# Weight loads begun ahead of their stages, key-tile sums on GpSimd in a cross attention, and a 32-wide self attention without GpSimd

**Profile.** The page is one execution under the profiler, slowest core; times in us unless marked ns, Lnnn a source line. Parts: engine busy times, 40 slices in busy tenths (PEclk is TensorE's granted clock), DMA queues, the critical chain, the costliest instruction groups (busy, mean ns, idle before and its releaser), DMA issues. The chain is left out here.

```text
span 2531.6 us, 45399 instructions
## 1 busy us (share of the span) xinstructions
PE 1952.1 (77%) x17125; PEld 1062.2 (42%) x17125; DVE 1258.9 (50%) x2694; ACT 945.4 (37%) x1346; POOL 379.4 (15%) x312
## 2 busy tenths in 40 slices
PE   2862466888898728987898487438999999998498
PEld 1541243232233414653456255323555445554365
DVE  2752267787878233336633377254444444452322
ACT  1530143265656432220254134122444444444133
POOL 2110112000000000004543034101111011100100
PEclk8985578588879859998999667655999999999699
DMA  5417923132221001101000100011211121110010
GB/s 175 112 36 212 295 56 80 29 79 60 71 70 48 14 0 50 37 12 55 1 2 1 34 1 2 25 29 46 47 45 34 38 47 45 34 36 2 17 34 25
DMA packets 170755, 128.82 MB, mean 51 GB/s; under 512 B 22036, under 2 KB 156380, under 8 KB 169948
## 3 DMA queue, kind: packets, MB, share of 16 engines
q1 hardware_dynamic: 170588, 126.50, 18.6%
HBM read 64.94 MB, written 38.68 MB: 41 GB/s over the span
## 5 line engine op out<-in xcount | busy, mean ns | idle before, releaser
L1800 DVE TENSOR_REDUCE ta_mxp<-ps 128x1 f32<-128x401 f32 x512 | 267.1, 570 | 313.6 <-PE ps L1725 313.6
L784 DVE TENSOR_REDUCE ac_mxp<-ps 128x1 f32<-128x401 f32 x512 | 273.6, 567 | 58.3 <-PE ps L631 50.4
L856 ACT ACTIVATE ac_prob<-ps 128x1024 f32<-128x1024 f32 (+1 forms) x208 | 210.0, 1023 | 116.1 <-PE ps L667 114.1
L1822 ACT ACTIVATE ta_prob<-ps 128x2048 f32<-128x2048 f32 (+1 forms) x112 | 196.5, 1755 | 147.4 <-PE ps L1761 147.4
L631 PE MATMUL ps<-ac_kb,ac_qz 50*128 50x401 bf16 x512 | 185.7, 397 | 39.6 <-DVE ac_mxp L784 19.7
L699 PE MATMUL ps<-ac_prob,ac_vs 128*32 128x256 f32 (+1 forms) x1664 | 153.7, 444 | 4.2 <-ACT ac_prob L856 4.1
L1725 PE MATMUL ps<-ta_kb,ta_qb 96*128 96x401 bf16 x512 | 138.5, 354 | 17.8 <-DMA ta_kb<-ta_kh 12.1
L1757 PE MATMUL ps<-qxf,ta_k 32*128 32x256 f32 (+1 forms) x1664 | 133.6, 405 | 10.7 <-ACT ta_shiftT L1840 9.2
L631 PEld LDWEIGHTS ps<-ac_kb,ac_qz 50*128 50x128 bf16 x512 | 48.4, 97 | 207.4 <-DVE ac_mxp L784 175.9
L1777 PE MATMUL ps<-ta_prob,ta_vs 128*32 128x256 f32 (+1 forms) x1664 | 131.5, 388 | 0.0
L1777 PE MATMUL ps<-ta_prob,ones 128*32 128x256 f32 (+1 forms) x1664 | 128.4, 380 | 0.0
(11 more groups left out here) (317 smaller groups left out, 3556.7 us busy)
## 6 DMA issues: line engine op xcount, KB each, us to landing
ta_kb<-ta_kh SPq DMA_DIRECT2D x128, 100.1 KB, 2.2
vc<-c_vt SPq DMA_DIRECT2D x48, 256.0 KB
ac_vs<-vc SPq DMA_DIRECT2D x16, 768.0 KB
ac_kb<-kc SPq DMA_DIRECT2D x32, 200.1 KB, 3.6
ta_kb<-ta_kl SPq DMA_DIRECT2D x64, 100.1 KB, 2.2
v<-p_vt SPq DMA_DIRECT2D x16, 256.0 KB
a_vs<-v SPq DMA_DIRECT2D x32, 128.0 KB
e_wi<-in_e_in SPq DMA_DIRECT2D x8, 512.0 KB, 3.6
```

The lines of the kernel that those rows point to most:

```text
L784: v.tensor_reduce(o, i, AX.X, ALU.max).then_inc(scores_read.s, 1)
L856: a.activation(prob[0:rows, ring, 0:n], banks[0:rows, 0:n], ACT.Exp, scale=scale).then_inc(exp_done.s, 1)
L1800: v.tensor_reduce(mxp[:, qt * G + g, c:c + 1], k.ps[:, turns.bank(slot), 0:401], AX.X, ALU.max).then_inc(scores_read.s, 1)
L1822: a.activation(prob[0:rows, n % 2, :, 0:w], k.ps[0:rows, 2:6, 0:w], ACT.Exp, scale=scale).then_inc(exp_done.s, 1)
```

**Starting point.**

- median of 3 runs: 2521.16 us
- the profiled execution: 2533.43 us
- its span, first to last instruction: 2531.6 us
- TensorE busy, share of the span: 77%
- VectorE, ScalarE, GpSimd busy: 50%, 37%, 15%
- mean granted TensorE clock: 0.837

**Reference program.**

```
x = LN(x + attention(x))            # 16 heads, causal
x = LN(x + self + cross(x, ctx))    # 16 heads of 8; ctx: 4 x 1601 rows, width 64
x = LN(x + sinkhorn_experts(x))     # 8 experts, top 2, plan by 20 Sinkhorn iterations
x = LN(x + rotary_attention(x))     # 16 heads of 64
x = LN(x + two_units(x, ctx))       # unit a1: 32-wide masked self attention, unit a2: cross attention; each with an MLP
x = LN(x + routed_experts(x))       # 8 experts, the best one
```

**Change tried.**

`stage_load` is split where the data are needed later: `stage_begin_load` only issues DMAs, `stage_end_load` only waits. The loads have semaphores of their own. w0 and the context begin at the start, w0 is awaited behind the transposes of x, the context ahead of `stage_context`. w1, wf, a1's weights, the centroids and wc1 begin ahead of the Sinkhorn stage. a2's weights go in four pieces into places of wx that a1 has done with (`SECOND_HOME`), three pieces with b2 behind a1's attention, the fourth at the start of a2. The weight tiles live longer for that, and to make room `stage_wide` and `stage_cross` keep their `sums` in xT, `stage_wide` its `inv` in w1. 

In `stage_narrow` TensorE makes a pass of ones over either key tile, and the division goes to VectorE between the first reduction and the masks; GpSimd has nothing left in the loop. In `stage_cross` GpSimd adds the two key tiles in five of the seven steps (`ADDED`), with two buffers for the sums (z and yT), and TensorE makes one pass of ones over the sum a step later; the probabilities have three buffers. GpSimd's division now comes in step 1 and its halves in step 2 of a group, each behind that step's addition.

```diff
+def stage_begin_load(nc, k, *loads):
+    with nc.Block() as block:
+        @block.sync
+        def _(sp):
+            for got, moves in loads:
+                for dst, src in moves:
+                    sp.dma_start(dst, src).then_inc(k.sems[got].s, 16)
+def stage_end_load(nc, k, got, count):
+    with nc.Block() as block:
+        @block.sync
+        def _(sp):
+            sp.wait_ge(k.sems[got].s, k.sems[got].at(16 * count))
+    k.sems[got].passed(16 * count)
...
 # stage_narrow, TensorE
-                    pe.wait_ge(added.s, added.at(s + 1))
-                    for g in range(G):
-                        ins = pe.matmul(k.ps[head(g), 6, N:2 * N], k.ones[:, 0:D], both[:, s % 2, g, :],
-                                        start=False, stop=True, skip_group_check=True)
+                    for t in range(2):
+                        for g in range(G):
+                            ins = pe.matmul(k.ps[head(g), 6, N:2 * N], k.ones[:, 0:D], prob[:, s % 2, g, t, :],
+                                            start=False, stop=(t == 1), skip_group_check=True)
...
 # stage_narrow, VectorE
+                def divide(s):
+                    v.wait_ge(inverted.s, inverted.at(s + 1))
+                    v.wait_ge(out_read.s, out_read.at(s + 1))
+                    v.tensor_tensor(out[:, s * N:(s + 1) * N], sums[:, s % 2, 0:N], inv[:, s % 2, :],
+                                    ALU.mult).then_inc(divided.s, 1)
+
                 for s in range(-3, NS):
                     if s + 3 < NS:
                         maxima(s + 3, 0)
+                    if s > 0:
+                        divide(s - 1)
                     if 0 <= s + 1 < NS:
                         masks(s + 1)
...
+ADDED = (0, 1, 2, 4, 5)
...
 # stage_cross
-        prob = sb("prob", [P, 2, G, 512])
+        prob = sb("prob", [P, 3, G, 512])
...
-                        for ones in (False, True):
+                        for ones in (False,) if p in ADDED else (False, True):
...
+                    if p - 1 in ADDED:
+                        m = sums_made(s, p - 1)
+                        pe.wait_ge(added.s, added.at(m))
+                        for g in range(G):
+                            ins = pe.matmul(k.ps[32 * g:32 * g + 32, 6, N:2 * N], k.ones[:, 0:32], both[m % 2][:, g * N:(g + 1) * N],
+                                            start=False, stop=False, skip_group_check=True)
...
-                    if n > 1:
-                        a.wait_ge(probs_used.s, probs_used.at(n - 1))
+                    if n > 2:
+                        a.wait_ge(probs_used.s, probs_used.at(n - 2))
+                        a.wait_ge(added.s, added.at(sums_made(*divmod(n - 3, STEPS))))
...
+                def add(s, p):
+                    n, m = s * STEPS + p, sums_made(s, p)
+                    g_.wait_ge(exp_done.s, exp_done.at(n + 1))
+                    if m > 2:
+                        older, at = divmod(m - 3, len(ADDED))
+                        g_.wait_ge(probs_used.s, probs_used.at(older * STEPS + ADDED[at] + 2))
+                    g_.tensor_tensor(both[m % 2].rearrange("p (g n) -> p g n", g=G), prob[:, n % 3, :, 0:N], prob[:, n % 3, :, N:2 * N],
+                                     ALU.add).then_inc(added.s, 1)
+
                 for s in range(-2, NS):
-                    if s + 2 < NS:
-                        halves(s + 2)
-                    if s > 0:
-                        divide(s - 1)
+                    for p in range(STEPS):
+                        if s >= 0 and p in ADDED:
+                            add(s, p)
+                        if p == 1 and s > 0:
+                            divide(s - 1)
+                        if p == 2 and s + 2 < NS:
+                            halves(s + 2)
...
 # decoder
-            stage_load(nc, k, [(w0[:, :], d["w0"]), (wc0[0:CC, :], d["wc0"]), (wc0[CC:P, :], d["wc0"])])
+            stage_begin_load(nc, k, ("got_w0", [(w0[:, :], d["w0"]), (wc0[0:CC, :], d["wc0"]), (wc0[CC:P, :], d["wc0"])]),
+                             ("got_ctx", [(cT0[0:CC, :], d["ctxT"]), (cT0[CC:P, :], d["ctxT"])]))
             stage_transpose(nc, k, k.x, [(k.xT, None, None)])
+            stage_end_load(nc, k, "got_w0", 3)
...
+                stage_begin_load(nc, k, ("got_w1", [(w1[:, :], d["w1"]), (wf[:, :], d["wf"])]),
+                                 ("got_wx1", [(wx[:, :], d["wa1"])]),
+                                 ("got_cent", [(k.col[CC:P, lny:lny + 2], d["col"][0:CC, lny:lny + 2]),
+                                               (cent[:, :], d["cent"]), (wc1[0:CC, :], d["wc1"]),
+                                               (wc1[CC:P, :], d["wc1"])]))
                 stage_logits(nc, k, sub(w0, W0, "gate"), plan, -1.0 / SINK_EPS)
                 stage_sinkhorn(nc, k, plan)
...
+                if unit == "a2":
+                    stage_begin_load(nc, k, ("got_wx2", [(sub(wx, WX, "li1"), sub(d["wa2"], WX, "li3"))]))
...
                         stage_narrow(nc, k, "t" + unit, 32 ** -0.5, qs, ks, vv, oo)
+                        stage_begin_load(nc, k, ("got_wx2", [(sub(wx, WX, SECOND_HOME[n]), sub(d["wa2"], WX, n))
+                                                             for n in ("q", "li1", "li2")] + [(b2[:, :], d["b2"])]))
```

More of the change, by code:

```diff
@@ L1064, in stage_project_rotary, with stage_wide @@
     act.passed(len(vunits))
-def stage_wide(nc, k, name, scale, q, kk, vv, out):
+def stage_wide(nc, k, name, scale, q, kk, vv, spare, out):
     NS, D = B * 8, 64
@@ L1085, in stage_wide @@
         mx = sb("mx", [P, 2, 4])
-        sums = sb("sums", [P, 2, 2 * N])
-        inv = sb("inv", [P, 2, N])
+        sums = k.xT[:, :].rearrange("p (n c) -> p n c", n=2)
+        inv = spare[:, 0:2 * N].rearrange("p (n c) -> p n c", n=2)
         def head(h):
@@ L1305, in stage_narrow @@
         pm = sb("pm", [P, 2, 2, G, P])
-        both = sb("both", [P, 2, G, N])
         onesb = sb("onesb", [P, P], BF16)
@@ L1432, in _ @@
                         split(s + 3)
+                divide(NS - 1)
             @block.scalar
@@ L1464, in _ @@
                         results(s)
[L1466 to L1482, removed]
-                    if s > 0:
-                        divide(s - 1)
-                divide(NS - 1)
     for s_, n_ in ((scores, 2 * NS), (scores_read, 2 * NS), (negmax, NS), (shift_t, NS), (shift_in, NS), (st_ready, NS),
                    (exp_done, NS), (probs_used, NS), (out_read, NS), (logged, NS), (inverted, NS),
-                   (divided, NS), (masked, 2 * NS), (added, NS), (vec, NS)):
+                   (divided, NS), (masked, 2 * NS), (vec, NS)):
         s_.passed(n_)
@@ L1645, in stage_queries, with stage_cross @@
     vec.passed(16)
-def stage_cross(nc, k, name, scale, cT, wk, wv, q, qh, ql, out):
+def stage_cross(nc, k, name, scale, cT, wk, wv, q, qh, ql, both, out):
     NS = B * 4
@@ L1666, in tiles_of, with sums_made @@
         return [t for t in (2 * p, 2 * p + 1) if t < KT_CTX]
+    def sums_made(s, p):
+        return s * len(ADDED) + sum(a <= p for a in ADDED)
     def half(s):
@@ L2459, in row @@
             return sub(k.row, ROW, name)
+        wx = sb_in(whole, "wx", [P, WX_N])
+        wc1 = sb_in(whole, "wc1", [P, WC1_N])
+        cent = sb_in(whole, "cent", [P, E])
+        middle = ExitStack()
+        w1 = sb_in(middle, "w1", [P, W1_N])
+        wf = sb_in(middle, "wf", [32, WF_N])
         with ExitStack() as ctx:
@@ L2487, in decoder @@
                 stage_project(nc, k, "p1", heads, (k.xT, sub(w0, W0, "xv"), row("xv"), v1))
[L2488 to L2492 removed]
+                stage_end_load(nc, k, "got_ctx", 2)
+                stage_context(nc, k, "c0", sub(wc0, WC0, "ck"), sub(wc0, WC0, "cv"), col("xck"),
+                              row("xcv"), kc, vc, cT0, T_CTX)
                 stage_attention(nc, k, "a1", N, 8 ** -0.5, "causal", q1, k1, v1, o1)
@@ L2536, in decoder @@
                 ln = "ln1" if unit == "a1" else "ln2"
-                stage_load(nc, k, [(wx[:, :], d["w" + unit])])
+                place = dict.fromkeys(("q", "k", "v", "li1", "li2", "li3"))
+                place.update({n: n for n in place} if unit == "a1" else SECOND_HOME)
+                if unit == "a2":
+                    stage_begin_load(nc, k, ("got_wx2", [(sub(wx, WX, "li1"), sub(d["wa2"], WX, "li3"))]))
                 stage_norm(nc, k, k.x, k.x, row(ln + "_g"), row(ln + "_b"))
```

54 lines of the change are left out of this document (24 added, 30 removed).

**Forecast.** No single engine was taken to bound the kernel, a row of stages with barriers between. Terms 44 + 28 + 25 = 97 us off the profiled 2533.4 gave 2436, from the median 2521.2 the forecast 2424 us; range 2409 to 2454.

**After the run.** The edit saved 3.7% of the run time.

The changed kernel takes 2431.9 us in the median (2426.1 to 2440.1) against 2520.6 for the one before: a ratio of 0.9634, interval 0.9591 to 0.9676, so 88.7 us less. Run again with five rounds it gave 2429.1 against 2526.0: 0.9607 (0.9575 to 0.9640), 96.9 us less. The forecast was 97.

What follows compares the result with a forecast made beforehand.

Steps and rivals of the forecast that it cites:

- The loads: Load waits in stages where nothing else runs: beginning these loads ahead was to win 44 us.
- the 4.2 us of cover: First projection: fifth unit complete at 37.04, its stores' turn at SyncE only at 41.24, so a late buffer was mostly hidden.
- the 5 us I took: First projection: the context's transfer was to make the first unit's q stores land about 5 us later.
- the 2.7 us behind the first load: Start of the kernel: first load beside the transposes of x, saving 2.7 us; first q store some 2.7 us earlier.
- The cross attention: Last cross attention: GpSimd sums save five passes of ones per group, 32.5 us; after VectorE's losses 28, bounds 20 and 33.
- the negation's price: Cross attention: VectorE's small negation meets GpSimd's sum of step 5; TensorE waits 0.3 to 0.4 us per group, some 5 in all.
- Rival (2): Cross attention: each group's negation waits for a whole addition, 35 us against 32.5 won; 2454 us, chance 0.08.
- The self attention: 32-wide self attention without GpSimd: steps of 5.3 us, 84 us for fifteen against 109.6, a gain of 25.
- A clock above 0.9: 32-wide self attention: sign expected in the profile, granted clock above 0.9 where it was 0.70.
- Rival (1): 32-wide self attention: clock does not recover; 2449 us with nothing won there, 2492 at the lower level throughout; chance 0.18.
- (3): Loads are not hidden, or the context delays the first projection by its whole 17 us; 2468 with none hidden, chance 0.05.
- (4): Cross attention: weightings wait for GpSimd's sums and the clock falls; slower, 2617 us with a third at lower level, chance 0.03.

**Why the prediction was right, and where it wasn't.**

**The loads: 44 forecast.** The stages gave 43.8 (57.25 to 13.49), and the runs with the loads alone 42 by the whole time. The first projection lost 1.4 where I took 1, so the size is nearly right, but by luck: the 4.2 us of cover are a misreading. The row at 36.36 in the earlier trace rows is the last part of the fourth unit; the fifth has its own at 39.48. And the unit that comes late is the third, complete at 33.90 before, with its turn at SyncE some 12 issues behind 28.45, near 34.8 by an estimate from that row: about 0.9 us of cover. The delay was also smaller than the 5 us I took, 2.7 (7.1 for 4.4). Nor did the 2.7 us behind the first load reach the first store whole: the projection began 1.5 us earlier (17.32 for 18.85), and in the first profile the meeting with GpSimd, which I had not thought of, left 0.27 of it. Not in the sum at all was what a separate issue stage does to the clock of the stage behind it, 1.6 us in a1's output.

**The cross attention: 28 forecast.** Measured 24.6 in the first profile, 28.1 to 28.3 in those where the clock rose as early as before. Five passes less and the negation's price make 1.82 us per group in the forecast, 1.88 in the trace; the negation took 0.80 us, and held back it is worth 0.40, where I had 0.3 to 0.4. TensorE waited for no sum. Rival (2), a whole addition of 2.34 us in each group, is out, though only because the negation comes 1.6 us behind the sum's start (1912.92 for 1911.31).

**The self attention: 25 forecast, 31.5 to 32.6 measured.** The mechanism is right: masks at 0.68, steps of 5.27 for 5.3, and GpSimd's company as the cause, by the run that put it back. The term was undersized at its ends. The last interval is 3.84 us and the first two make 14.1, so the fifteen make 81.1 instead of 84; and from the last exponential to the end of the stage it is 6.7 us for 10.1, which I left out. "A clock above 0.9" holds for the steps (1.00), not for the stage with its start (0.88).

Rival (1) did not come about here, but the run with the unused sum is that rival in part: waits of 1.78 us in every second step, clock 0.88. The Trainium skill (TensorE: Matmul & The Clock Gate, "HAM oscillation — how this bites in real kernels") describes waits between bursts of matmuls that bring the clock down; its case waits for DMAs, and longer. The rows here agree in direction, 1.00 with waits of 0.24 us and 0.88 with these. Rivals (3) and (4) are excluded by SyncE's and TensorE's waits above.

**The sum.** Terms of 42, 28 and 32 make 102 by the stages; the two measurements of the whole, 88.7 and 96.9, have intervals of 82 to 103 and 91 to 107. They can't tell 97 from 102, because a1 and ac alone differ by up to 24 us from one execution to the next.

**What to carry to other kernels.**

Before giving GpSimd a sum, look at which VectorE instructions with SBUF operands start while it runs and who waits for them: the same 2.35 us addition cost 0.4 us in a group of 34 in one stage and, in the mean, 1.6 us in a step of 5.3 in another. If only one small instruction is in the way, let GpSimd wait for it: that won 0.40 us per group. A load begun ahead is better issued from a stage that runs anyway, since a stage of its own costs its length and can cost the next stage its clock, and not just ahead of another stage's loads or stores on the same queue.

**What was not expected.**

Two instructions that start 0.01 us apart can decide 1.4 us of a stage, a delay that looks the same from outside can have another cause in the next execution, and a stage's first microseconds decide 3.7 us through the clock: with identical code the first group of the cross attention took 37.2 or 40.8 us. The two attentions with no edit at all ranged from 513.8 to 537.9 us over 13 profiles, so a single profile's span compares two versions of this kernel no better than to 1%; stage lengths do.
